# Order of the small-tile products on TensorE, and where the two rotary products of k are added

## What was changed

On TensorE the scores of tile m and both weighings of tile m-1 stand one behind the other, after both projections; the values of the next tile come after them. On ScalarE the copy of those values comes behind the first four exponentials. GpSimd adds the two rotary parts of k into `rot_k[:, 0]`, and TensorE turns that alone. The inverse root of q's norms moves behind the rotation of k.

```diff
                 # GpSimd
-                def rsqrt(it, m):
-                    for w in range(2):
+                def rsqrt(it, m, w):
...
                 def rotate_k(it, m):
...
                     pool.tensor_tensor(o[:, 1, :, H2:HD], kn[:, :, 0:H2], rot[:, 3, t, H2:HD]...).then_inc(k_rotary_parts.sem, 1)
+                    pool.wait_ge(k_rotary_parts.sem, k_rotary_parts.at(it, m + 1))
+                    pool.tensor_tensor(rot_k[:, 0], rot_k[:, 0], rot_k[:, 1], ALU.add).then_inc(k_rotated.sem, 1)
...
-                            rsqrt(it, m + 1)
+                            rsqrt(it, m + 1, 0)
                             rotate_k(it, m + 1)
+                            rsqrt(it, m + 1, 1)
                         add_y(2 * m)
                         add_y(2 * m + 1)
                 # ScalarE
                         decay(it, b, 2 * m + 1)
+                        softmax(m, 0, (0, 1, 2, 3))
                         if ahead:
                             from_turn_bank(it, ring, vals[:, (m + 1) % MT], bank[2][:, :])
-                        softmax(m, 0, (0, 1, 2, 3))
                 # TensorE
                 def turn_qk(it, m, w):
-                    t, done = ((rot_q, q_rotary_parts), (rot_k, k_rotary_parts))[w]
+                    done = (q_rotary_parts, k_rotated)[w]
                     pe.wait_ge(done.sem, done.at(it, m + 1))
                     for r in range(PAIRS):
-                        for part in range(2):
-                            ins = pe.matmul(bank[w][:, r * P:(r + 1) * P], t[:, part, r * P:(r + 1) * P], ident[:],
-                                            start=(part == 0), stop=(part == 1), is_transpose=True)
+                        if w:
+                            ins = pe.transpose(bank[1][:, r * P:(r + 1) * P], rot_k[:, 0, r * P:(r + 1) * P], ident[:])
+                        else:
+                            for part in range(2):
+                                ins = pe.matmul(bank[0][:, r * P:(r + 1) * P], rot_q[:, part, r * P:(r + 1) * P], ident[:],
+                                                start=(part == 0), stop=(part == 1), is_transpose=True)
...
                         if ahead:
                             project(it, m + 1, 1)
+                            project(it, m + 1, 0)
+                        scores(m)
                         if behind:
                             weigh(it, copied[0], m - 1, 0)
-                        if ahead:
-                            project(it, m + 1, 0)
-                        scores(m)
+                            weigh(it, copied[1], m - 1, 1)
                         if ahead:
                             values(it, ring, (m + 1) % MT)
-                        if behind:
-                            weigh(it, copied[1], m - 1, 1)
                         scan_c(2 * m)
```

More of the change, by code:

```diff
@@ L351, in build @@
         k_rotary_parts = count("k_rotary_parts", TU, True)
+        k_rotated = count("k_rotated", TU)
         qkT_filled = count("qkT_filled", 2 * TU, True)
@@ L670, in _ @@
                 pool.memset(edge, 0.0)
-                def rsqrt(it, m):
-                    for w in range(2):
[L675 to L684, removed]
+                def rsqrt(it, m, w):
+                    n = 2 * m + w
+                    h8 = slice(w * HEADS, (w + 1) * HEADS)
+                    if m >= 1:
+                        pool.wait_ge(rnorm_done.sem, rnorm_done.at(it, n - 1))
+                    wait_alone(pool, sumsq_done.sem, sumsq_done.at(it, n + 1))
+                    pool.tensor_scalar(sumsq_c[:, h8], sumsq[:, m % 2, h8], 1e-24, 1.0, ALU.max, ALU.mult).then_inc(sumsq_clipped.sem, 1)
+                    pool.wait_ge(sumsq_clipped.sem, sumsq_clipped.at(it, n + 1))
+                    pool.wait_ge(exp_done.sem, exp_done.at(it, 2 * (m - 1)))
+                    pool.tensor_tensor(rnorm[:, m % 2, h8], sumsq_c[:, h8], pow_half[:, 0:HEADS], ALU.pow).then_inc(rnorm_done.sem, 1)
                 def rotate_k(it, m):
@@ L696, in rotate_k @@
                     pool.tensor_tensor(o[:, 1, :, H2:HD], kn[:, :, 0:H2], rot[:, 3, t, H2:HD].unsqueeze(1).to_broadcast([P, HEADS, H2]), ALU.mult).then_inc(k_rotary_parts.sem, 1)
+                    pool.wait_ge(k_rotary_parts.sem, k_rotary_parts.at(it, m + 1))
+                    pool.tensor_tensor(rot_k[:, 0], rot_k[:, 0], rot_k[:, 1], ALU.add).then_inc(k_rotated.sem, 1)
                 it0 = pool.snap(l * NB)
-                rsqrt(it0, 0)
+                rsqrt(it0, 0, 0)
                 rotate_k(it0, 0)
+                rsqrt(it0, 0, 1)
                 meet(pool, "pool", l * 3 + 3)
```

## What the kernel has to compute

```python
# attention, 8 heads of 64, window 64: 128 keys for each query
q = l2norm(h @ wq) * qs;  k = l2norm(h @ wk) * ks;  v = h @ wv
q = q * cos * scale + rotate_half(q) * sin * scale
k = k * cos / scale + rotate_half(k) * sin / scale
attn = softmax(mask(8 * q @ k_window.T));  x = x + (attn @ v_window) @ wo
# scan, for each of 16 states (8 in each of the two passes)
h_s = exp(A_s * delta) * h_s + (B_s * u);  y = y + C_s * h_s
```

## Baseline

| what | before |
|---|---|
| median of 3 runs | 1806.67 us (1806.55 to 1808.63) |
| profiled execution | 1805.18 us, span 1803.3 us |
| busy over the span | PE 1564.2, DVE 1251.8, ACT 882.3, POOL 800.4 us |
| 400 to 440 us: busy of 40 us | PE 40.00, DVE 34.06, ACT 27.68, POOL 26.29; granted PE clock 1.00 |
| 900 to 940 us: busy of 40 us | PE 40.00, DVE 33.72, ACT 28.45, POOL 26.60; granted PE clock 1.00 |
| 1400 to 1803 us: busy of 403 us | PE 301.22, DVE 260.74, ACT 134.44, POOL 120.75 |

### Its profile

The page is one execution under the profiler, slowest core; times in us unless marked ns, Lnnn a source line. Parts: engine busy times, 40 slices in busy tenths (PEclk is TensorE's granted clock), DMA queues, the critical chain, the costliest instruction groups (busy, mean ns, idle before and its releaser), DMA issues. The chain is left out here.

```text
span 1803.3 us, 33621 instructions
## 1 busy us (share of the span) xinstructions
PE 1564.2 (87%) x10588; PEld 960.3 (53%) x10588; DVE 1251.8 (69%) x2707; ACT 882.3 (49%) x2096; POOL 800.4 (44%) x875
## 2 busy tenths in 40 slices
PE   3499999999979699999999989469999718889895
PEld 1256666666634366666666633335555315657574
DVE  5488888888856488888888855545454356787854
ACT  2467676767632367677676622124343203333343
POOL 3366666666511366666666511323232153243310
PEclk9699999999989899999999989579999868999898
DMA  4001000101010101110100050000000000000001
GB/s 122 12 23 28 23 21 20 26 15 26 22 49 0 31 16 28 26 26 17 26 20 15 21 144 0 0 1 0 0 0 0 1 0 1 1 0 0 0 1 47
DMA packets 35675, 36.50 MB, mean 20 GB/s; under 512 B 6207, under 2 KB 25750, under 8 KB 35606
## 3 DMA queue, kind: packets, MB, share of 16 engines
q1 hardware_dynamic: 35606, 35.64, 7.9%
HBM read 14.66 MB, written 2.10 MB: 9 GB/s over the span
## 5 line engine op out<-in xcount | busy, mean ns | idle before, releaser
L944 ACT ACTIVATE scratch<-bank,big,scratch 128x128 f32<-128x128 f32 x512 | 228.6, 460 | 5.7 <-DVE big L1238 5.7
L708 POOL TENSOR_TENSOR big<-big 128x512 f32 (+1 forms) x128 | 163.3, 1276 | 151.3 <-DVE big L1256 151.3
L684 POOL TENSOR_TENSOR scratch<-scratch,pow_half 128x8 f32<-128x8 f32 x128 | 212.1, 1657 | 10.8 <-POOL scratch L680 0.3
L1682 PE MATMUL bank<-scratch 128*128 128x512 f32 x256 | 140.2, 632 | 26.9 <-DMA scratch<-big 16.9
L1089 ACT ACTIVATE scratch<-bank,scratch 128x512 f32<-128x512 f32 x128 | 81.9, 684 | 156.4 <-PE bank L2034 139.9
L1249 DVE TENSOR_TENSOR_SCAN big<-big,bank 128x512 f32<-128x512 f32 x128 | 152.9, 1195 | 2.3
L897 ACT ACTIVATE scratch<-bank 128x512 f32<-128x512 f32 x192 | 114.0, 594 | 82.8 <-PE bank L1687 81.2
L2034 PEld LDWEIGHTS bank<-scratch 128*128 128x128 f32 x1024 | 127.1, 198 | 47.1 <-issue 37.9
L1174 DVE TENSOR_REDUCE scratch<-scratch 128x8 f32<-128x512 f32 x128 | 87.7, 686 | 92.3 <-ACT scratch L892 92.3
L2034 PE MATMUL bank<-scratch 128*128 128x128 f32 x1024 | 129.8, 283 | 20.1 <-DVE scratch L1588 18.2
L1796 PE MATMUL bank<-big,scratch 128*128 (+1 forms) x256 | 137.5, 619 | 0.3 <-DVE big L1256 0.3
(11 more groups left out here) (240 smaller groups left out, 3279.6 us busy)
## 6 DMA issues: line engine op xcount, KB each, us to landing
scratch<-scratch SPq DMA_DIRECT2D x112, 128.0 KB, 2.3
big<-in_L_attn_x SPq DMA_DIRECT2D x16, 256.0 KB, 4.4
scratch<-in_L_attn_W SPq DMA_DIRECT2D x4, 512.0 KB
scratch<-big SPq DMA_DIRECT2D x16, 128.0 KB, 2.3
out<-scratch SPq DMA_DIRECT2D x4, 512.0 KB, 3.2
scratch<-big SPq DMA_DIRECT2D x16, 127.8 KB, 2.3
scratch<-in_L_ffn_wqkv SPq DMA_DIRECT2D x2, 768.0 KB
scratch<-in_L_attn_h_w SPq DMA_DIRECT2D x4, 256.0 KB
```

Of the source, the lines that this page charges most:

```text
L684: pool.tensor_tensor(rnorm[:, m % 2, h8], sumsq_c[:, h8], pow_half[:, 0:HEADS], ALU.pow).then_inc(rnorm_done.sem, 1)
L708: pool.tensor_tensor(batch(y_all, b), batch(y_all, b), ch[:, s % 2], ALU.add).then_inc(y_added.sem, 1)
L944: ins = act.activation(probs[:, eo, r], bank[4 + eo][:, r * KEYS:(r + 1) * KEYS], ACT.Exp, scale=rnorm[:, m % 2, HEADS + h:HEADS + h + 1], ...
L1682: pe.matmul(bank[w][:, :], hpad[:, WIN + t * P:WIN + (t + 1) * P], wqkv[:, w], start=True, stop=True).then_inc(proj_filled.sem, 1)
```

## Timing with the edit

The edit saved 2.5% of the run time.

The changed kernel takes 1762.18 us (median of 4 runs, 1759.77 to 1765.54) against 1807.51 us of the kernel before in the runs beside it. The ratio is 0.975, with a 95% interval of 0.9732 to 0.9769: about 45 us faster.

A forecast was written before the change was run, and what follows sets the result against it. TensorE was taken to set the pace. Turns (0.44 us) and shape changes (0.38) save 0.82 us a tile, 51 us over 62 tiles; less 3 us of waits, 48 us gained: 1759 us, between 1745 and 1784.

The forecast's parts named there:

- Four turns instead of eight: TensorE's turn of k: four products last 0.60 us where eight last 1.04, so 0.44 us a tile go.
- Small products together: TensorE's small products: three stretches a tile become one; two entries of 0.09 and two exits of 0.10 go, 0.38 us.
- Small waits: TensorE waits on later releases by other engines: about 0.05 us a tile, 3 us in all, set against the gain.
- The sum of k and q's root: GpSimd before k's turn: the sum adds about 1.27 us, but q's root leaves the rotation's front; about a microsecond was spare.
- The other side: Late values' copy or late sum of k makes TensorE wait 1.1 us every tile: about 1824 us; chance of slower 0.05.

## Review

### Why the prediction was right

**Result.** The prediction said 1759 us, between 1745 and 1784; the kernel took 1762.18. The main cause of the 45 us is TensorE's own time: a query tile takes 12.22 us instead of 13.05, 0.83 us less, where 0.82 was forecast, and TensorE was busy without a gap before and after (40.00 of 40 us from 400 to 440 us).

**Four turns instead of eight.** The prediction took 0.44 us a tile from the duration of four and of eight turns. With the change to k alone (sum on GpSimd, one turn, orders of before) a tile took 12.62 us, 0.43 less, and the kernel 1785.58 us.

**Small products together.** The prediction took 0.38 us a tile: three stretches of small products became one, each with an entry of 0.09 and an exit of 0.10 us. With the new orders on TensorE and ScalarE alone a tile took 12.66 us, 0.39 less, and the kernel 1784.78 us. The sum was right, its parts were not, and that they met is luck.

- A weighing that stands apart costs more than 0.19 us. With the second weighing put behind the values again, and GpSimd's sum late enough that nothing waited, a tile took 12.57 us against 12.22: 0.35 for one more stretch. By the starts on PE, two groups of 16 weighings take 1.24 us where one of 32 takes 1.08, the values in front of a weighing 1.05 instead of 0.97, and the scan's product behind one 0.96 instead of 0.86.
- Moving the first weighing away from between the projections brought much less. That kernel (12.57 us) differs from the one with the change to k alone (12.62 us) mainly in the place of the first weighing, and so only by 0.05. One reason is that going from scores to weighings is itself a change of shape (64 by 64 to 128 by 64), so of six changes three went, not four. The scores take 0.97 us in front of the weighings (412.93 to 413.90 above); in the kernel before they took 0.98 in front of the values, which use the whole array:

```profile
403.70 1.05 PE L1790 MATMUL bank<-scratch 64*64 64x128 f32 x32
404.68 1.12 PE L1687 MATMUL bank<-scratch 128*128 128x512 f32 x2
```

- The other reason is a new wait of about 0.17 us, told under the small waits. Of the 0.35 that a stretch costs, 0.05 came and 0.17 went to the wait; the 0.13 left over would be the price of the change from scores to weighings, an estimate by subtraction that no run measured alone.

So nearly all of the 0.38 came from joining the second weighing to the first. The Trainium skill says in "TensorEngine Tiling (Array Packing)", section "Key Properties", that changing the tiling mode drains TensorE. The traces agree in that each change of shape costs some 0.1 us or more; a drain as such is not visible in them.

**Small waits.** The prediction set aside 0.05 us of wait a tile, 3 us in all. In the steady tiles PE's rows show none in brackets, but one of another size hides between the projections of k and of q, which now follow each other. The four products take 1.97 us from the first start to the mask's (410.72 to 412.69), while four products of the scan of the same length take 1.71 (415.95 to 417.66); the change to small products adds 0.09, and some 0.17 us are left over. The program lets the projection of q wait until ScalarE has copied the turned q of the tile before. ScalarE's copy (L941) and the loads of the weights for the projections, 2 and 2:

```profile
410.92 0.60 ACT L941 ACTIVATE scratch<-bank 128x512 f32<-128x512 f32 x1 [0.90 <-PE bank L1702]
```

```profile
410.61 0.30 PEld L1686 LDWEIGHTS bank<-scratch 128*128 128x128 f32 x2
411.63 0.30 PEld L1686 LDWEIGHTS bank<-scratch 128*128 128x128 f32 x2 [0.72 <-issue]
```

The copy ends at 411.52 and the weights for q are loaded only at 411.63. In the kernel before, the first weighing stood between the two projections, 0.62 us long, and covered this. No run takes the wait away, so that it is worth the whole 0.17 us is read from the trace and not shown by an experiment.

The other loss that the prediction missed lies at the start of each layer, where the engines meet before the first tile and nobody works beside GpSimd. There the sum adds to the chain, and GpSimd now stands idle until k's norm is applied, time that q's root used to fill. The timeline of POOL in the kernel after, first layer:

```profile
77.72 0.25 POOL L680 TENSOR_SCALAR scratch<-scratch 128x8 f32<-128x8 f32 x1 [6.13 <-DVE scratch L1178]
...
80.80 1.09 POOL L694 TENSOR_TENSOR scratch<-scratch 128x512 f32<-128x512 f32 x1 [0.98 <-DVE scratch L1185]
...
83.47 1.26 POOL L698 TENSOR_TENSOR scratch<-scratch 128x512 f32<-128x512 f32 x1
...
85.16 1.66 POOL L684 TENSOR_TENSOR scratch<-scratch,pow_half 128x8 f32<-128x8 f32 x1
```

From the first clip to the end this takes 9.10 us (77.72 to 86.82); before it took 6.83 (76.20 to 83.03). The idle 0.98 us ahead of L694 and the sum of 1.26 are nearly all of the difference. TensorE's first values came 14.48 us after its first projection instead of 12.23, in the second layer 14.45 instead of 12.21: 4.5 us lost in all. So 0.83 times 62 tiles, 51.5 us, less 4.5 gives 47 us; the medians differ by 45.3. The remaining 2 us are not settled and are less than the runs of the kernel after scatter.

**The sum of k and q's root.** The prediction held that the sum can hide because q's root leaves the front of the rotation. In the steady tiles the sum ends 0.41 us before TensorE turns k. With q's root put back in front TensorE waited 44.2 us for the sum and the kernel took 1813.08 us in one run, slower than before the change.

**The other side.** The prediction's way to a loss was 1.1 us of wait in every tile, 1824 us, from a late copy of the values or a late sum. The late copy hardly matters: with the copy early again the kernel took 1764.49 us. A loss of that size did appear, but by a way that the prediction had not seen. With the second weighing put behind the values, a small VectorE product met GpSimd's new sum, took 1.16 us instead of 0.16, and the kernel took 1839.42 us; with GpSimd's sum started 0.33 us later it took 1783.18. In the traced execution of the changed kernel that product ends 0.03 to 0.06 us before the sum starts in every steady tile. With the change to k alone the two started within 0.02 us of each other, and in four tiles the sum was the first, the product took 1.28 us and the tile 13.75. Whether some tiles of the slower, untraced runs of the changed kernel (1761 to 1766 us) did so too is open.

### What to carry to other kernels

Where TensorE runs without a gap, removed products and removed changes of product shape shorten each round by what the rows show; count every change of shape, also between two small ones, and join products of the same shape first. When a reordering puts two products next to each other, look at what the second waits for: PE's rows can look gapless while the weights for it are loaded late. Work handed to an idle engine is free only as far as the path through that engine has slack; what goes beyond must be taken off that path elsewhere, as q's root was here. After such a move look at what runs beside the new instruction, because one small VectorE product that reads two SBUF operands can cost a microsecond in every round; and look at the start of each layer, where nothing hides the new work.

### What the runs showed that was not expected

- A VectorE product of 128 by 4 elements, both operands in SBUF, took 1.16 us when GpSimd's sum of 128 by 512 had started 0.13 us before it, and 0.16 us when it came first. The kernels with and without the collision took 1839.42 and 1783.18 us, though GpSimd did the same work.
- The same collision appeared in four tiles of the kernel with the change to k alone, where the sum started some 0.01 us ahead of the product: a hundredth of a microsecond decides over 1.1 us.
- A projection directly behind another waited some 0.17 us for ScalarE's copy, and no row of PE shows this as idle time.
- Scores of 64 by 64 hold TensorE as long in front of 128-by-64 products as in front of whole-array ones (0.97 and 0.98 us), and 32 weighings in one group take 1.08 us where twice 16 take 1.24.
